# In-place FP4 rounding, paired x tiles, halved h passes and four heads per transpose in a macaron block

**Trace summary.** One profiled execution on the slowest core, in us unless ns is written; L12 is line 12 of the kernel. 1 busy time (PEld: TensorE's weight loads), 2 busy tenths in 40 slices (PEclk: granted clock), 3 DMA queues, 4 the chain that ended last, 5 costly groups with the idle time before them and its releaser, 6 DMA issues. The chain is left out here.

```text
span 270.1 us, 4177 instructions; the slowest of 8 cores (267.3 to 270.1 us)
## 1 busy us (share of the span) xinstructions
PE 198.3 (73%) x1314; PEld 155.3 (57%) x1314; DVE 204.9 (76%) x411; ACT 133.6 (49%) x281; POOL 172.4 (64%) x227
## 2 busy tenths in 40 slices
PE   0004597765988986678898997979973988966765
PEld 0002367664987985565444443438972888965654
DVE  3669988899798999767767569883987799894410
ACT  2215375356345343239986888984443434341210
POOL 4499998989459567603644447793498686495411
PEclk9999999995999998879999999999996899997777
DMA  6910000000000000000000000000000000010010
GB/s 145 273 58 0 0 1 1 2 1 0 0 2 0 1 0 2 0 0 4 0 2 0 2 0 2 4 0 2 0 0 2 1 19 19 4 39 0 19 41 19
DMA packets 4021, 4.52 MB, mean 17 GB/s; under 512 B 288, under 2 KB 3744, under 8 KB 4000
## 3 DMA queue, kind: packets, MB, share of 16 engines
q1 hardware_dynamic: 4000, 4.26, 5.5%
HBM read 3.21 MB, written 1.05 MB: 16 GB/s over the span
## 5 line engine op out<-in xcount | busy, mean ns | idle before, releaser
L648 PE MATMUL duo<-gu_hi,xT_hi 128*128 128x352 f32 x128 | 44.3, 347 | 4.5 <-DVE h L816 4.5
L566 ACT ACTIVATE area<-duo 128x1024 f32<-128x1024 f32 (+3 forms) x64 | 42.6, 708 | 9.1 <-PE duo L708 9.0
L649 PE MATMUL duo<-gu_lo,xT_hi 128*128 128x352 f32 x128 | 41.9, 329 | 0.0
L677 PE MATMUL turn_a<-dn_hi,hT_hi 128*128 128x256 f32 x96 | 32.5, 338 | 10.2 <-DVE hT_lo L849 5.2
L461 POOL TENSOR_SCALAR_AFFINE_SELECT area<-area 128x512 f32<-128x512 f32 x32 | 21.1, 665 | 18.2 <-ACT area L566 18.2
L445 POOL TENSOR_TENSOR h_q<-h_code,h_ns 128x704 f32<-128x704 bf16 x16 | 24.1, 1506 | 13.4 <-DVE h_code L841 13.4
L651 PE MATMUL duo<-gu_hi,xT_lo 128*128 128x352 f32 x128 | 31.4, 327 | 0.0
L678 PE MATMUL turn_a<-dn_lo,hT_hi 128*128 128x256 f32 x96 | 31.0, 323 | 0.0
L677 PEld LDWEIGHTS turn_a<-dn_hi,hT_hi 128*128 128x128 f32 x96 | 22.3, 232 | 13.2 <-DVE hT_lo L849 6.4
L648 PEld LDWEIGHTS duo<-gu_hi,xT_hi 128*128 128x128 f32 x128 | 24.9, 195 | 5.9 <-issue 5.6
L450 POOL TENSOR_TENSOR x<-x,y_sb 128x256 f32<-128x256 f32 x16 | 14.3, 898 | 21.7 <-ACT y_sb L553 21.7
(11 more groups left out here) (131 smaller groups left out, 511.1 us busy)
## 6 DMA issues: line engine op xcount, KB each, us to landing
x<-in_L_attn_x SPq DMA_DIRECT2D x2, 512.0 KB, 8.3
out<-x SPq DMA_DIRECT2D x8, 128.0 KB, 1.7
area<-in_L_ffn_w_down SPq DMA_DIRECT2D x2, 352.0 KB, 7.8
area<-in_L_ffn_w_gate SPq DMA_DIRECT2D x1, 384.0 KB, 3.2
area<-in_L_ffn_w_up SPq DMA_DIRECT2D x1, 384.0 KB, 6.4
area<-in_L_ffn_w_gate SPq DMA_DIRECT2D x1, 256.0 KB, 7.3
area<-in_L_ffn_w_up SPq DMA_DIRECT2D x1, 256.0 KB, 7.9
area<-in_L_ffn_w_gate SPq DMA_DIRECT2D x1, 64.0 KB, 8.7
```

What stands on the lines that cost most here:

```text
L566: act.activation(prob[kt][:, 2 * hp:2 * hp + 2, :], duo[DUO_OF["score", n]][:, :, 0:S - kt * P], ACT.Exp, scale=float(HD) ** -0.5).then_in ...
L648: pe.matmul(o, hi[:, k, :], gu_hi[:, k, col:col + HALF], start=(k == 0), stop=False)
L649: pe.matmul(o, hi[:, k, :], gu_lo[:, k, col:col + HALF], start=False, stop=False)
L677: pe.matmul(y_bank, hi[:, k, :], dn_hi[:, k, :], start=(k == 0), stop=False)
```

**Timings so far.**

- time, median of 3 runs: 273.83 us (272.06 to 274.17)
- profiled execution, slowest core's span: 270.1 us
- span of the 8 cores: 267.3 to 270.1 us
- VectorE busy: 204.9 us, 76%, 411 instructions
- TensorE matmul busy: 198.3 us, 73%, 1,314 instructions
- GpSimd busy: 172.4 us, 64%, 227 instructions
- ScalarE busy: 133.6 us, 49%, 281 instructions
- first feed-forward matmul: between 35 and 40 us
- first score matmul: between 120 and 125 us

**Reference program.**

```
def fp4_quant_dequant(x):                       # blocks of 16 along the last dim
    scale = max(max|xb| / 6, 1e-12)
    q = GRID[searchsorted(MID, |xb / scale|)] * sign(xb) * scale    # grid 0 .5 1 1.5 2 3 4 6
def fp4_linear(x, w):  return fp4(x) @ fp4(w).T
def ffn(x):            h = silu(fp4_linear(x, w_gate)) * fp4_linear(x, w_up)
                       return fp4_linear(h, w_down)
# x: (16, 512, 256) f32, w_gate and w_up: (704, 256), w_down: (256, 704)
x = x + 0.5 * ffn(layernorm(x))
x = x + causal_attention(layernorm(x))          # 16 heads of 16, q = k = v, scores / 4
x = x + 0.5 * ffn(layernorm(x))
```

**Change tried.**

- Rounding is done in place. x is handled in pairs of tiles (512 columns) and h and the weights in halves (352 or 384 columns). The separate buffers for normalised values, sums, codes and quantised values are gone.
- The bf16 magnitudes of x, of h and of most weight halves go to one SBUF buffer, `mags`, with one owner at a time; the odd halves of the gate and up weights use a second one, `far_mags`.
- Where the first pass added, it now subtracts; the scale back uses the denominator already made, and constants absorb the factor.
- x_den moves from VectorE to GpSimd. The add of y moves from GpSimd to VectorE and reads PSUM, so the copy on ScalarE goes. The split copy of the queries moves from ScalarE to VectorE.
- Queries: each head is laid out twice, so four heads fit one transpose. A score is now two matmuls, over 32 rows and over 16 rows. Diagonal pieces 2 and 3 share one PSUM pair and one exponential: 48 instead of 64.
- The down product uses 64 rows in its last piece and a matmul more. h is transposed into one region of two banks.
- All five order tables are new. The first scores now come between tiles of the first feed-forward.

```diff
@@ TENSOR_ORDER, around the first scores
-    turn_h:14 turn_h:15 turn_q:0 down:6 turn_q:1 score:0 down:7 turn_q:2 score:1 score:2 turn_q:3 score:3
+    gate_up:11 turn_h:3 down:2 turn_x:6 down:3 gate_up:12 turn_x:7 turn_h:4 gate_up:13 gate_up:14 turn_q:0
+    gate_up:15 score:0 down:4 score:1 score:2 turn_q:1 score:3 score:4 pv:0 score:5 pv:1 turn_h:5 score:6
@@ buffers
+        mags = sb("mags", [P, 512], BF16)[:, :]
+        far_mags = sb("far_mags", [P, 512], BF16)[:, :]
-        xc, x_n, x_y, x_q = (sb(n, [P, 2, D]) for n in ("xc", "x_n", "x_y", "x_q"))
-        x_mag, x_code = (sb(n, [P, 2, D], BF16) for n in ("x_mag", "x_code"))
+        xb = sb("xb", [P, 2, 2, D])
-        h, h_n, h_y, h_q = (sb(n, [P, 2, I]) for n in ("h", "h_n", "h_y", "h_q"))
-        h_mag, h_code = (sb(n, [P, 2, I], BF16) for n in ("h_mag", "h_code"))
+        hb = sb("hb", [P, HBUF, I])
@@ scalar
+            def take_mags(until, count):
+                if mags_free:
+                    act.wait_ge(*mags_free.pop())
+                mags_free.append((until, count))
-            def h_mags(i):
-                act.wait_ge(q["h_norm"], i + 1)
-                at_least(act, q["h_code"], i - 1)
-                act.activation(h_mag[:, i % 2, :], h_n[:, i % 2, :], ACT.Abs, scale=MAGIC).then_inc(q["h_mag"], 1)
+            def h_mags(n):
+                act.wait_ge(q["h_norm"], n // 2 + 1)
+                take_mags(q["h_code"], n + 1)
+                act.activation(mags[:, 0:HALF], h_half(n), ACT.Abs, scale=MAGIC).then_inc(q["h_mag"], 1)
@@ vector
-            def h_grid_y(i):
-                dve.wait_ge(q["h_mag"], i + 1)
-                dve.scalar_tensor_tensor(out=h_y[:, i % 2, :], in0=h_mag[:, i % 2, :], scalar=1.5 * MAGIC,
-                                         in1=h_n[:, i % 2, :], op0=ALU.max, op1=ALU.add).then_inc(q["h_y"], 1)
+            def h_grid_y(n):
+                dve.wait_ge(q["h_mag"], n + 1)
+                dve.scalar_tensor_tensor(out=h_half(n), in0=mags[:, 0:HALF], scalar=1.5 * MAGIC, in1=h_half(n),
+                                         op0=ALU.max, op1=ALU.subtract).then_inc(q["h_y"], 1)
+            def add_y(i):
+                dve.wait_ge(q["y"], i + 1)
+                dve.scalar_tensor_tensor(out=x[:, i % NT, :], in0=y_bank, scalar=0.5 / NUDGE ** 3, in1=x[:, i % NT, :],
+                                         op0=ALU.mult, op1=ALU.add).then_inc(q["x_added"], 1)
-                for to, lo_rows in ((keyT, key_lo), (queryT, query_lo)):
-                    op = dve.scalar_tensor_tensor(out=to[:, G % 2, v, :], in0=hi, scalar=lo_rows[:, 0:1], in1=q_bank[v],
-                                                  op0=ALU.mult, op1=ALU.subtract)
+            def q_hi(G):
+                dve.tensor_copy(qA[:, G % 2, :], q_bank).then_inc(at["q_hi"], 1)
+            def q_parts(G):
+                dve.scalar_tensor_tensor(out=qB[:, G % 2, :], in0=qA[:, G % 2, :].bitcast(F32), scalar=lo_rows[:, 0:1],
+                                         in1=q_bank, op0=ALU.mult, op1=ALU.subtract).then_inc(at["q_parts"], 1)
@@ tensor
-                    rows = slice(SLOTS * HD * hh, SLOTS * HD * hh + 3 * HD)
-                    mm = pe.matmul(duo[which][:, hh, 0:S - kt * P], keyT[rows, G % 2, hp, kt * P:(kt + 1) * P],
-                                   queryT[rows, G % 2, hp, kt * P:S], start=True, stop=True)
+                    for hh in range(2):
+                        rows = slice(32 * (2 * hp + hh), 32 * (2 * hp + hh) + 32)
+                        pe.matmul(duo[hp][:, hh, to:to + width], qA[rows, G % 2, keys], qB[rows, G % 2, queries],
+                                  start=True, stop=False)
+                    for hh in range(2):
+                        rows = slice(32 * (2 * hp + hh), 32 * (2 * hp + hh) + HD)
+                        mm = pe.matmul(duo[hp][:, hh, to:to + width], qB[rows, G % 2, keys], qA[rows, G % 2, queries],
+                                       start=False, stop=True)
```

More of the change, by code:

```diff
@@ L45 @@
[L45 to L54, removed]
@@ new lines @@
+    gate_up:15 score:0 down:4 score:1 score:2 turn_q:1 score:3 score:4 pv:0 score:5 pv:1 turn_h:5 score:6
+    score:7 pv:2 pv:3 score:8 turn_h:6 down:5 turn_q:2 score:9 down:6 score:10 score:11 pv:4 turn_h:7 score:12
+    score:13 pv:5 pv:6 pv:7 turn_o:0 score:14 turn_q:3 down:7 score:15 score:16 pv:8 score:17 turn_o:1 score:18
+    score:19 pv:9 score:20 score:21 pv:10 pv:11 score:22 turn_q:4 score:23 pv:12 pv:13 score:24 turn_o:2
+    score:25 pv:14 pv:15 score:26 turn_q:5 score:27 turn_o:3 score:28 score:29 pv:16 score:30 score:31 pv:17
@@ new lines @@
+    pv:18 score:32 pv:19 score:33 turn_q:6 score:34 pv:20 score:35 turn_q:7 score:36 turn_o:4 score:37 pv:21
+    score:38 pv:22 score:39 pv:23 score:40 score:41 turn_o:5 pv:24 score:42 pv:25 score:43 pv:26 pv:27 score:44
+    turn_x:8 score:45 score:46 turn_o:6 pv:28 score:47 gate_up:16 gate_up:17 pv:29 pv:30 pv:31 turn_x:9 turn_o:7
+    turn_x:10 gate_up:18 gate_up:19 gate_up:20 turn_x:11 gate_up:21 gate_up:22 turn_h:8 turn_x:12 gate_up:23
+    turn_x:13 gate_up:24 gate_up:25 turn_h:9 down:8 gate_up:26 turn_x:14 gate_up:27 turn_h:10 down:9 gate_up:28
@@ L119 @@
-    mask:25 mask:26 x_quant:8 add:5 mask:27 x_norm:10 x_quant:9 x_norm:11 mask:28 add:6 mask:29 x_quant:10
-    mask:30 x_quant:11 mask:31 add:7 rstd:3 h_norm:8 h_norm:9 x_norm:12 x_norm:13 h_quant:8 x_quant:12
-    x_quant:13 h_quant:9 x_norm:14 x_norm:15 h_norm:10 h_norm:11 x_quant:14 x_quant:15 add_y:8 h_quant:10
-    add_y:9 h_quant:11 h_norm:12 h_quant:12 h_norm:13 h_norm:14 add_y:10 add_y:11 h_quant:13 h_quant:14
-    h_norm:15 add_y:12 h_quant:15 add_y:13 add_y:14 add_y:15
+    consts:0 w_norm:0 w_norm:1 w_quant:0 rstd:0 w_norm:2 w_norm:3 x_den:0 w_quant:1 x_norm:0 w_quant:2 x_ns:0
@@ new lines @@
+    w_quant:3 x_quant:0 w_norm:4 x_den:1 rstd:1 x_norm:1 w_quant:4 w_norm:5 x_ns:1 x_quant:1 x_den:2 x_ns:2
+    x_norm:2 w_quant:5 h_norm:0 x_quant:2 ones:0 h_norm:1 h_quant:0 x_den:3 h_norm:2 x_ns:3 h_quant:1 h_norm:3
+    h_quant:2 x_norm:3 h_quant:3 h_norm:4 x_quant:3 h_quant:4 attn_rstd:0 h_norm:5 h_norm:6 mask:0 h_quant:5
+    mask:1 mask:2 mask:3 h_quant:6 h_norm:7 mask:4 h_quant:7 mask:5 mask:6 mask:7 add:0 mask:8 mask:9
+    attn_rstd:1 mask:10 mask:11 mask:12 mask:13 add:1 mask:14 mask:15 add:2 mask:16 mask:17 add:3 mask:18
@@ L124 @@
+    mask:19 mask:20 rstd:2 mask:21 x_den:4 mask:22 mask:23 x_norm:4 mask:24 mask:25 add:4 x_ns:4 mask:26 mask:27
+    x_quant:4 mask:28 x_den:5 mask:29 x_norm:5 x_ns:5 mask:30 mask:31 add:5 x_quant:5 add:6 add:7 h_norm:8
+    rstd:3 x_den:6 x_ns:6 x_norm:6 h_quant:8 h_norm:9 x_quant:6 x_den:7 x_ns:7 x_norm:7 h_quant:9 h_norm:10
+    x_quant:7 h_norm:11 h_quant:10 h_norm:12 h_quant:11 h_norm:13 h_quant:12 h_norm:14 h_quant:13 h_norm:15
+    h_quant:14 h_quant:15
 """
@@ L145, in macaron_kernel @@
     NG = H // GH
-    NGRP = B * NG
     NQ = NF // TPS
     HK = 4
-    SLOTS = 4
+    SC = 6
+    HBUF = 3
     assert KD == 2 and NI == 6 and IR == 64 and HALF <= 512 and TPS == 4 and NG == 4
-    duo_units = [unit for unit in steps(TENSOR_ORDER) if unit[0] in ("gate_up", "score")]
-    DUO_OF = {unit: k % 2 for k, unit in enumerate(duo_units)}
     ctx = ExitStack()
@@ L166, in macaron_kernel @@
         duo = [ctx.enter_context(nc.psum_tensor(f"duo{i}", [P, 2, 512], F32)) for i in range(2)]
[L167 to L172 removed]
+        turn = ctx.enter_context(nc.psum_tensor("turn", [P, 2, 512], F32))
+        turn_a, turn_b = turn[:, 0, :], turn[:, 1, :]
+        h_bank = turn[:, :, :].rearrange("p b n -> p (b n)")[:, 0:NI * P]
+        near = ctx.enter_context(nc.psum_tensor("near", [P, 512], F32))[:, :]
+        mags = sb("mags", [P, 512], BF16)[:, :]
+        far_mags = sb("far_mags", [P, 512], BF16)[:, :]
+        x_bank = near[:, 0:D]
+        y_bank = near[:, 0:D]
+        attn_o = near
+        q_bank = turn_b
+        o_bank = turn_a
         x = sb("x", [P, NT, D])
@@ L181, in macaron_kernel @@
         neg_half = sb("neg_half", [P, TPS])
-        key_lo, query_lo = (sb(n, [P, 1]) for n in ("key_lo", "query_lo"))
+        lo_rows = sb("lo_rows", [P, 1])
         class Norm:
@@ L270, in per_block, with pair, tile @@
             return v.rearrange("p (n b) -> p n b", b=1).broadcast_to([P, n, BLK])
+        def pair(v, j):
+            return v[:, j % 2, :, :].rearrange("p t n -> p (t n)")
+        def tile(v, i):
+            return v[:, (i // 2) % 2, i % 2, :]
         def w_rows(w):
@@ L279, in w_blocks, with w_bank_name, w_half, far @@
             return v[:, w, 0:WCOLS[w] // BLK]
-        W_BANKS = (duo[0][:, 0, :], duo[0][:, 1, :], duo[1][:, 0, :], duo[1][:, 1, :], attn_o, attn_t)
-        W_BANK_NAMES = (("duo", 0, 0), ("duo", 0, 1), ("duo", 1, 0), ("duo", 1, 1), "attn_o", "attn_t")
+        W_BANKS = (("duo", 0, 0), ("duo", 0, 1), ("duo", 1, 0), ("duo", 1, 1), "turn_a", "turn_b")
+        W_BANK_OF = (0, 1, 2, 3, 4, 5, 2, 3, 4, 5, 4, 5)
+        def w_bank_name(m):
+            return W_BANKS[W_BANK_OF[m]]
```

(156 more changed lines are left out.)

471 lines of the change are left out of this document (189 added, 282 removed).

**After the run.** Faster: a run takes 7.3% less time than it did.

The changed kernel takes 253.14 us (median of 5 runs, 253.01 to 261.45) against 273.83 us (272.06 to 274.65). The ratio is 0.9266, 95% interval 0.9217 to 0.9315: faster by 20.7 us. In some executions the cores of one die run at a lower clock than those of the other and the time is longer; the ratios and intervals leave these out, the medians do not. The profiled execution has a span of 251.7 us on its slowest core.

The account below looks back on a forecast made before the run. VectorE was taken to pace the feed-forward, PE and ScalarE attention, one tile's chain the end. Sum: 20 (VectorE work) + 10 (order) - 6 (scores) - 5 (buffer) = 19 us less; 255 us, range 244 to 270.

Parts of the forecast that it names:

- less VectorE work: Rounding passes over x and h, query and key passes: 18 to 25 us less work on VectorE, summed as 20.
- the new order: Attention starts with half the first feed-forward left, each using engine time free in the other: 8 to 12 us gained.
- the doubled score matmuls: Attention on PE: 22.7 us more busy time at worst, partly hidden by overlapping row groups and exponentials; 6 in the sum.
- the single magnitude buffer: The shared buffer lengthens each tile's chain, mostly at the end: 2 to 6 us lost, 5 in the sum.
- The step that failed: VectorE sets the pace in the feed-forward stages; 18 to 25 us less work, mostly there, entered the sum as 20.
- The queries: Four query and key passes on VectorE, 23.6 us, become a copy and one pass, about 11.8 us.
- An x pass of 512 columns: Rounding x on VectorE over pairs of tiles: about 740 ns a pass, 23.5 us becoming 11.8.
- The halved h passes: VectorE passes over h, halved in length and doubled in number: 1008 ns becomes perhaps 2 x 600, some 6 us more.
- the strongest case against: One magnitude buffer serialises every half tile and doubled score matmuls fill PE, eating the gain: 280 us; slower 0.10.

**Why the number was right and several of its terms were not.**

The kernel was forecast at 255 us, 244 to 270, and took 253.1. The forecast summed four terms: 20 us for less VectorE work, 10 for the new order, 6 lost to the doubled score matmuls, 5 lost to the single magnitude buffer.

**The main cause is the order: attention starts between tiles of the first feed-forward.** Resorting the tables of the changed kernel so that attention again follows the first feed-forward, with every instruction kept, took it from 253.1 back to 273.7 us, the time of the kernel before (ratio 0.998, interval 0.994 to 1.002). The forecast reasoned that VectorE had a third of its time free in attention and paced the feed-forward, so that work of the two fits together. That held in part, and the term was mis-sized: forecast 8 to 12 us, measured 20.5. Two things make it up. On cores with nearly the same mean clock, 0.92 to 0.93, the old order takes 263.5 to 265.0 us and the new one 250.8 to 251.7, so about 13 us are the filling of free time (an estimate, as a like mean doesn't say that the same stretches were slow). The other 7 or so come with the clock, for which the forecast had no term: with attention alone its mean on the eight cores was 0.71 to 0.81 in that stage, with the end of the feed-forward mixed in 0.81 to 0.95. Nor is the overlap free. With one score matmul in both orders, core 3 at 0.91 and 0.95, attention took 56 us alone and 66 us mixed, against a start some 25 us earlier.

**Less VectorE work: the amount was right, its worth was not.** 18 to 25 us less was forecast, 18.8 us measured (204.9 to 186.1). But putting 15.4 us of it back cost about 7 us: the execution in which no core fell below a clock of 0.92 took 260.6 us against 253.1, and a core at 0.921 took 258.6 us where the changed kernel's at 0.925 take 250.8 to 251.7. (The median of four, 265.9 us, is set by three executions whose slowest core was at 0.890.) The step that failed is the one that counted a busy microsecond of VectorE as a microsecond of time. Three quarters of what was put back are query passes, which fall into attention, where VectorE is busy 42 of 71 us. In the second feed-forward VectorE even has 5 us more work than before and the stage is 9 us shorter, at a clock of 0.98 against 0.90; what freed it wasn't isolated.

**The amount was right because errors cancel.** The terms named in the forecast add up to 17.5 us less (11.7 for x, 11.8 for the queries, 6 back for h), and 20 was then taken. The queries came out as forecast: 23.6 us became 11.3. An x pass of 512 columns was put at 740 ns, after a query pass of that width that reads PSUM. The x passes read both inputs from SBUF and took 1067 and 996 ns on average, between 627 and 1710, while the query passes took 736 to 748 each time. The Trainium skill, "SBUF — State Buffer", section "Who interferes with whom", says that a VectorE instruction with two SBUF inputs contends with a GpSimd instruction that reads SBUF. The trace agrees: on core 1 the four x passes with no large GpSimd instruction beside them took 630 to 690 ns, and the longest, 1710 ns, ran beside one for 1160 of them. The halved h passes cost 10.6 us more for both, not 6, and the rounding of the weights 5 us more, which the forecast left out. What made up for these was left out too: the transposed h is split in one pass and not three (19.9 to 15.2 us), the copy of the values left VectorE (10.3 to 6.2 us for values and layout), h_den fell from 6.4 to 3.0 us.

**The doubled score matmuls: under-priced.** About 6 us were taken for them, on the ground that row groups overlap and exponentials hide the rest. Leaving the second one out took the kernel to 240.1 us: in all they cost 13.1 us. Of these, some 5 us are the matmuls themselves, close to the forecast: at a clock of 0.978 to 0.979 cores take 240.1 to 241.2 us with them and 235.0 to 235.9 without. The rest is the lower clock, a step that the forecast didn't have. The row that showed 18.41 of 20 us busy on PE in attention had said that there is little room there, and in the changed kernel it is 68.7 of 71.

**The single magnitude buffer: no loss.** 2 to 6 us were forecast, mostly at the end, and the strongest case against had built 280 us on it. With a second buffer the fastest core of each run took 239.8 to 240.5 us, against 240.1 to 241.9 with one (the medians are 252.8 and 253.1). ScalarE does wait 24 us in all for the buffer, but VectorE takes the passes one after the other in its table either way, and has other entries between them.

So an under-valued order, a third of it clock, covered an over-valued VectorE term and an under-priced PE term. That the sum came within 2 us of the measured time is in large part luck; that the kernel came out faster is not. Priced singly, the four terms come to some 16 us of the 20.7 (an estimate: 20.5 for the order, 9 for VectorE at the rate of 7.4 for 15.4, less 13.1 for the scores); the rest, with the freed bank and the exponentials in 48 calls, has no price of its own.

What stays open: whether the kernel before could have started attention as early with its own banks and work. It held the down product in one of the two banks of the h transposes; with that put back into the changed kernel, where h needs both banks at once, tables nearly unchanged, the time was 309.7 us. So the order and the freed bank belong together here, and the 20.5 us are what the order is worth in the changed kernel only. Nor were the resorted tables laid anew for the old order; one laid for it might do better than 273.7 us.

**What to carry to other kernels.**

When one stage fills PE and ScalarE and its neighbour fills VectorE and GpSimd, interleave them in the engine tables before shaving either: here taking that back alone cost the whole gain, and it needed buffers and PSUM banks that the two stages don't share. Price an instruction on the engine that is full in the stage where it lands; 15 us on VectorE cost 7, and 128 small matmuls on a full PE cost 13, more than half of it, by the estimate above, through the clock. Where several cores run the same program, read stages on a core without a slow stretch, compare variants on cores of like clock, and then ask separately why the slowest core is slow.

**What the runs showed of the hardware.**

TensorE's clock fell to its lower level while the engine had no gap. In the profiled execution of the changed kernel four cores ran about 20 us of attention at half the full clock, one about 17 us, and three didn't, with the same program. Core 1 and then core 3, the same windows around that stretch (columns as above):

```profile
120.00:133.00 13.00, 12.75 (x124) 7.79 (x120) 7.07 (x18) 8.68 (x12) 5.98 (x13) 1.00 0.01 2
133.00:154.00 21.00, 20.95 (x132) 10.48 (x132) 9.85 (x22) 9.17 (x11) 8.02 (x12) 0.51 0.00 1
154.00:170.00 16.00, 15.97 (x159) 7.80 (x155) 7.14 (x14) 12.88 (x17) 11.69 (x25) 1.00 0.01 2
```

```profile
120.00:133.00 13.00, 12.71 (x135) 7.65 (x132) 8.45 (x20) 8.94 (x11) 6.91 (x14) 1.00 0.01 2
133.00:154.00 21.00, 20.51 (x202) 11.16 (x200) 12.87 (x29) 15.68 (x20) 13.12 (x27) 1.00 0.01 2
154.00:170.00 16.00, 15.62 (x146) 9.80 (x144) 7.64 (x15) 12.36 (x18) 11.95 (x19) 1.00 0.00 1
```

Before the fall PE was busy 12.75 of 13 us on the one and 12.71 on the other. In the stretch core 1, at a granted clock of 0.51 (1.2 of 2.4 GHz for nearly all of it), got through 132 matmuls and core 3 through 202. Core 1 ended at 251.7 us, core 3 at 241.0. Since the slowest of eight cores is what counts, this takes about 10 us of the time measured, and the kernel would be at some 242 us without it (an estimate: 253.1 less the difference of those two spans).

The Trainium skill, "TensorE: Matmul & The Clock Gate", section "The HAM clock gate", says that the clock is set by how busy PE has been, and that it is at the lower level when idle. By the busy time of the trace, in which the ends of matmuls are modelled, PE was not idle here, so on this reading page and measurement differ, and the measurement decides: matmuls in flight all the time did not hold the clock.

In the last 5 us before it fell core 1 ran score matmuls over 32 and 16 rows, value products onto 32 columns and four transposes. The mean granted clock of the attention stage, lowest and highest of the eight cores in the profiled execution of each kernel, each in one window for all cores:

| | scores over 48 rows | over 32 and 16 rows | over 32 rows only |
|---|---|---|---|
| attention alone | 0.97 to 1.00 (kernel before) | 0.71 to 0.81 | 0.78 to 0.91 |
| with the end of the first feed-forward mixed in | not run | 0.81 to 0.95 (changed kernel) | 0.95 to 1.00 |

Both edits raise it, mixing in the large down products and leaving out the 16-row matmuls. On core 3 PE was busy 56 of 62 us of this stage in the kernel before, at full clock, and 51 of 56 in the kernel with attention alone and one matmul over 32 rows, at 0.91. Why the kernel before kept its clock, by the 48 rows or by something else that changed with them, was not isolated.
